# A transformer chain on 8 cores: the key-major masks of the cross-attention all added by TensorE, from bf16 views of one fp32 mask

## Chip, cores and metric

One Trainium2 chip; the program runs on all 8 of its cores, four to a die. The metric is the device time in microseconds (us) of the slowest core, 373.54 us before the change (median of 3 runs, 373.42 to 373.95).

## What is computed

Eight blocks are applied to `x` (2 x 256 tokens x 512), each as `x = x + block(layernorm(x))`: two attention blocks with a state-like write (`L0_xattn`, `L2_xattn`, called `rat` in the kernel), a feed-forward with 4-bit weights and a low-rank part (`L0_ffn`), two cross-attentions to `ctx_1024` (`L1_xattn`, `L3_xattn`), two base-plus-experts layers (`L1_ffn`, `L2_ffn`), and a feed-forward with fake quantisation (`L3_ffn`). The part that the change concerns is the cross-attention of L1, 32 query heads of 16 values over 8 key heads, 256 queries and 512 keys to a batch:

```
scores = jnp.einsum('bsgrd,btgd->bgrst', xq, xk) / math.sqrt(HEAD_DIM)
scores = scores + mask                     # mask: [256 queries, 512 keys], fp32, random
probs = jax.nn.softmax(scores, axis=-1)
out = jnp.einsum('bgrst,btgd->bsgrd', probs, xv)
```

## The kernel before

Each core takes one quarter of the tokens of one batch as its own; the stages up to the first mixture (`rat(0)`, `feed0`, `cross`, `mixture(0)`) are computed by each core for all 256 tokens of its batch, since the later attention needs them, and the stages after that mostly for the core's own tokens. There is no planner: every engine has its instruction stream written out by hand, and the streams meet in semaphores (`pe.wait_ge(*px_ok(0, n))` waits until the n-th event of that name). All loads are issued by SP (`_(sp)`, from line 448) on one queue, in the order written, and SP's own waits hold back everything behind them. TensorE (PE) is kept busy with filler matmuls where it would wait (`keep_warm`, `keep_warm_until`, line 528).

**The cross-attention stage** (PE `cross`, from line 957; ACT, from line 1560; DVE, from line 2021; POOL, from line 2398). Scores are made twice. Query-major: `score(m, h)` (line 981) puts 128 queries x 512 keys in PSUM, DVE adds the mask `mask_q` and takes the row maximum in one instruction (`maximum`, line 2018); 64 of these, 6 steps (`AHEAD`) ahead of their use. Key-major: for step j (32 of them: unit u = j // 4 of 4 heads, key tile kt = j % 4), PSUM banks 2 * (j % 2) and the next hold 128 keys x 2 x 512. Here the mask is put in first, then `key(j, h)` (line 1006) adds the products less the maximum on top (`start=False`), ACT takes the exponential of both banks (`exps`, line 1602), and `values(j)` (line 1023) multiplies with the values, four 32-column groups side by side. PE's order within step j is: mask matmuls of j (line 994), `values(j - 2)`, a turn of queries at s = 0 or s = 3 (line 971; s = j % 4) or of outputs at s = 2 in every second unit (line 1032), then `both(j + 6, j)`, the two scores and the two keys in pairs; in the last six steps the keys stand alone.

Where the mask comes from depends on j:

- even j: PE, `key_masks(j)`: eight bf16 matmuls 128x32 by 128x512 with `ident3`, a stack of identities, whose 128 rows hold the mask's bf16 part (rows 0 to 31), its bf16 remainder (64 to 95) and the remainder of that (96 to 127), so that their sum is the fp32 value. These parts, `mask3`, are made in the first attention from `mst`, an fp32 copy of two of the four key tiles: one ACT copy and, on DVE, a copy and three calls of `mask_parts` (lines 1287 to 1289, called at lines 1824 to 1826 and in the loop of the maxima, line 1834).
- odd j up to 27: ACT copies `maskk` into both banks (`key_mask`, after `exps`); PE's `key` waits for it (`mk_ok`).
- j = 29 and 31: DVE copies it, one bank at a time (line 2063), after `px_ok(j - 1)`.

**Loads.** Order on SP: `x`, `pos`, the weights of `rat(0)`, three loads of the context (the last is `ctxo`, line 465), the 8 loads of `mst` (line 470), `gq`, `uq`, `dq` of `feed0`, `mask_q`, `maskk`, `mask_o` and small ones. Then SP waits until the mask parts are done (`m3_ok`), as `gAraw` and its like lie where `mst` was. `mix_weights(0)` (`mw`, `mB`) follows in the same place after `al_ok` and `fb_ok`, then the weights of `rat(1)`, then `wg` and `wu` after `d_ok`. On POOL, `context_high` (line 2300) waits for `ctxo` and stands ahead of the reciprocal roots of the first read (lines 2238 and 2239), on which DVE (line 1762) and then PE (line 573) wait.

**feed0** (PE from line 870, lines 894, 902, 910, 919): 11 tiles f of the hidden layer. DVE has three instructions a tile (lines 1988, 1992, 1995), with waits for ACT between them; POOL one (line 2386), whose result PE's `low_down(f)` and `down(f)` use two tiles later.

## Time and profile before

| | us |
|---|---|
| median of 3 runs (lowest, highest) | 373.54 (373.42, 373.95) |
| profiled execution: span of its slowest core, core 5 | 371.5 |
| spans of the eight cores | 369.1 to 371.5 |
| busy in that span: PE / DVE / ACT / POOL | 337.3 / 215.5 / 187.7 / 86.9 |
| chain that ended last, shares: PE / DVE / ACT / issue / POOL / DMA | 58% / 22% / 5% / 5% / 4% / 3% |

For the profiled execution the page gives the span from the first to the last instruction and no other time of its own; the median of the runs lies 2.0 us above that span. The span can be read in stages by the lines: the first `rat` up to 91 us, `feed0` to 144 us, the cross-attention to 218 us, the first mixture to 238 us, the second `rat` to 292 us, the second mixture, the second cross-attention to 336 us, and the last feed-forward. PE's busy time includes fillers (line 528: 107.3 us), so its share says little; the chain and the gaps between starts say more. All times in the rows are us from the start of the span, unless marked ns.

### The profile page before, as it was taken

To read this page: it belongs to the slowest core of one execution; us is meant where nothing else is said; L and a number is where in the kernel's file an instruction comes from. 1 tells how busy PE (TensorE), PEld (TensorE's weight loads), DVE (VectorE), ACT (ScalarE), POOL (GpSimd) and SP (SyncE) were. 2 spreads that over 40 slices of the span, in tenths; PEclk is the share of its full clock that TensorE was granted. 3 is DMA by queue.
4 is the path that set the end of the run, shared out by engine and by line. 5 is a ranking of instruction groups with operands and counts; after the bars stand their busy time and mean duration, and the time that the engine had idled before them with its cause. 6 is when DMAs were issued, how large, how long until landed. Compare 5 with 4: busy or idle time off the path is not lost.

```text
span 371.5 us, 5965 instructions; the slowest of 8 cores (369.1 to 371.5 us)
## 1 busy us (share of the span) xinstructions
PE 337.3 (91%) x2230; PEld 218.1 (59%) x2230; DVE 215.5 (58%) x593; ACT 187.7 (51%) x325; POOL 86.9 (23%) x164
## 2 busy tenths in 40 slices
PE   6699989998899999999999979998998788998986
PEld 5477746756699976544444436675655545566344
DVE  4458938759454547777777454566351656865131
ACT  1567566559364551589999831265424105752010
POOL 3260426565512222200110126220030500001000
PEclk9969999999999999999999999999999999999999
DMA  7999994005000004994000000220000191000000
GB/s 179 218 335 327 316 244 108 0 19 183 0 2 0 2 0 150 298 328 162 2 0 3 2 0 2 83 117 3 0 2 0 39 305 54 0 3 3 0 0 16
DMA packets 11893, 32.51 MB, mean 88 GB/s; under 512 B 996, under 2 KB 4724, under 8 KB 11352
## 3 DMA queue, kind: packets, MB, share of 16 engines
q1 hardware_dynamic: 11864, 32.13, 29.1%
q8 instruction: 18, 0.29, 0.3%
q14 instruction: 11, 0.09, 0.1%
HBM read 32.00 MB, written 0.13 MB: 86 GB/s over the span
## 4 chain that ended last, share of the span: by engine, by line
PE 58%; DVE 22%; ACT 5%; issue 5%; POOL 4%; DMA 3%; SPq 1%; DVEq 0%; POOLq 0%; ACTq 0%
PE ps L528 8%; PE ps L894 5%; PE ps L981 4%; PE ps L1213 3%; DMA ctxo<-in_ctxo 3%; PE ps L1023 3%; PE ps L919 3%; PE ps L1113 2%; PE ps L971 2%; POOL rstd L2239 2%; PE ps L994 2%; PE ps L810 2%; PE ps L1234 2%; PE ps L1098 2%; PE ps L1167 2%
## 5 line engine op out<-in xcount | busy, mean ns | idle before, releaser
L528 PE MATMUL ps<-identr 128*128 128x512 f32 x351 | 107.3, 430 | 12.2 <-DVE x L1926 3.1
L528 PEld LDWEIGHTS ps<-identr 128*128 128x128 f32 x351 | 62.2, 195 | 34.7 <-DVE x L1926 3.9
L2018 DVE CUSTOM_DVE_ANT_0 junk<-ps,mask_q 128x512 bf16<-128x512 f32 x64 | 41.3, 688 | 14.1 <-PE ps L981 14.0
L1602 ACT ACTIVATE px<-ps 128x1024 f32<-128x1024 f32 x32 | 32.7, 1021 | 4.3 <-PE ps L1006 3.1
L981 PE MATMUL ps<-kx,qt 64*128 64x512 f32 x64 | 24.6, 464 | 0.9
L1006 PE MATMUL ps<-qm,kx 64*128 64x512 f32 x64 | 24.4, 467 | 0.1
L1023 PE MATMUL ps<-px,vx 128*32 128x256 f32 x256 | 19.9, 385 | 0.5 <-ACT px L1602 0.5
L1295 ACT ACTIVATE xnT<-ps 128x512 f32<-128x512 f32 x10 | 6.0, 598 | 25.0 <-PE ps L540 25.0
L2238 POOL TENSOR_SCALAR ve<-mv 128x1 f32<-128x1 f32 (+2 forms) x20 | 5.0, 251 | 57.8 <-DVE mv L1705 45.2
L981 PEld LDWEIGHTS ps<-kx,qt 64*128 64x128 f32 x64 | 10.0, 184 | 13.3 <-issue 6.5
L2283 POOL TENSOR_TENSOR u<-sp 128x384 f32<-128x384 f32 x6 | 5.8, 974 | 47.3 <-DVE sp L1901 47.3
L1295 ACT ACTIVATE ps<-maskk 128x1024 f32<-128x1024 f32 x14 | 14.4, 1029 | 3.7 <-DVE qst L2018 3.3
L2386 POOL TENSOR_TENSOR hl<-gp,hh 128x256 fp32r<-128x256 f32 (+1 forms) x11 | 8.1, 735 | 30.5 <-ACT hh L1295 30.5
L2104 DVE CUSTOM_DVE_ANT_0 ps<-ps,mask_o 128x512 f32<-128x512 f32 x16 | 11.1, 700 | 5.2 <-PE ps L1098 5.0
L1295 ACT ACTIVATE lgu<-ps 128x512 f32<-128x512 f32 (+1 forms) x11 | 6.6, 599 | 14.8 <-PE ps L902 14.8
L2239 POOL TENSOR_TENSOR rstd<-ve,powc 128x1 f32<-128x1 f32 (+2 forms) x20 | 13.6, 679 | 1.7
L1988 DVE SCALAR_TENSOR_TENSOR gp<-ps,gsc,lgu 128x256 f32<-128x256 f32 (+1 forms) x11 | 5.3, 484 | 14.3 <-ACT lgu L1295 14.3
L1654 ACT ACTIVATE sx<-ps,xmin 128x512 f32<-128x512 f32 x16 | 11.0, 688 | 4.7 <-DVE xmin L2104 4.4
L1305 ACT ACTIVATE ynT<-ps,rw 128x128 f32<-128x128 f32 x18 | 7.0, 454 | 10.6 <-PE ps L573 10.5
L2394 POOL CAST mh<-qst 128x8 fp32r<-128x8 f32 x8 | 1.5, 192 | 46.5 <-DVE qst L2018 46.5
L2271 POOL TENSOR_SCALAR_AFFINE_SELECT p<-p 128x256 f32<-128x256 f32 x16 | 7.4, 485 | 19.0 <-ACT p L1411 19.0
L1023 PEld LDWEIGHTS ps<-px,vx 128*32 128x32 f32 x256 | 6.3, 109 | 9.3 <-issue 4.7
(349 smaller groups left out, 762.4 us busy)
## 6 DMA issues: line engine op xcount, KB each, us to landing
wg<-in_wg SPq DMA_DIRECT2D x2, 1792.0 KB, 15.8
wu<-in_wu SPq DMA_DIRECT2D x2, 1792.0 KB, 25.1
wdn<-in_wd SPq DMA_DIRECT2D x2, 1792.0 KB, 13.8
mw<-in_mw SPq DMA_DIRECT2D x2, 1552.0 KB, 8.0
dq<-in_dq SPq DMA_DIRECT2D x1, 2816.0 KB, 33.2
gq<-in_gq SPq DMA_DIRECT2D x1, 2752.0 KB, 16.3
uq<-in_uq SPq DMA_DIRECT2D x1, 2752.0 KB, 24.2
rw<-in_rw SPq DMA_DIRECT2D x2, 1275.0 KB
```

The costliest lines, as they stand in the source:

```text
L528: pe.matmul(ps[:, bank, :].rearrange("p (n q) -> p n q", q=P), identr[:, :], identr[:, :].unsqueeze(1).broadcast_to([P, 4, P]), start=True ...
L894: pe.matmul(ps[0:w, MBANK[f % 2], m * T:(m + 1) * T], v(n)[:, c, fs], v(part)[:, c, :], start=(c == 0 and p == 0), stop=(c == DC - 1 and p ...
L919: mm = pe.matmul(ps[:, DBANK[t], :], v(part)[0:w, f, columns(t)], v("di")[0:w, f, :], start=(f == 0 and p == 0), stop=(f == F0 - 1 and p = ...
L981: pe.matmul(ps[:, score_bank(m, h), :], v("qt%d" % (u % 2))[rows(h), p * S + qt * P:p * S + (qt + 1) * P], kx[rows(h), u // 2, :], start=T ...
L1006: return pe.matmul(ps[:, 2 * (j % 2) + h, :], kx[rows(h), u // 2, columns(kt)], v("qm%d" % (u % 2))[rows(h), :], start=False, stop=True, s ...
L1023: mm = pe.matmul(ps[s0:s0 + SLOT, 6, 0:S], vx[:, kt, u // 2 * 2 + h, :], v("px%d" % (j % 4))[:, h, p * S:(p + 1) * S], start=(kt == 0), st ...
L1213: mm = pe.matmul(ps[own, 2 * m + blk, 0:W3], v("xqT")[:, c, own], v(name)[:, c, at:at + W3], start=(c == 0), stop=(c == DC - 1), skip_grou ...
L1295: return act.activation(dst, src, ACT.Copy, bias=bias, scale=scale)
L1602: act.activation(v("px%d" % (j % 4))[:, :, :], ps[:, bank:bank + 2, :], ACT.Exp).then_inc(px_ok.sem, 1)
L2018: dve.tensor_tensor_reduce(v("junk")[:, i % 2, :], ps[:, bank, :], mask, 1.0, -3.0e38, ALU.add, ALU.max, place).then_inc(xm_ok.sem, 1)
L2104: dve.tensor_tensor_reduce(ps[:, i % 3, :], ps[:, i % 3, :], v("mask_o")[:, :], -1.0, 3.0e38, ALU.add, ALU.min, v("xmin")[:, i:i + 1]).the ...
L2239: return pool.tensor_tensor(rstd[:, i:j], ve[:, i:j], v("powc")[:, 0:j - i], ALU.pow)
```

## The change

`mask3` becomes one fp32 tile of all four key tiles, `[128, 16, 256]`, loaded four times over into the four groups of 32 partitions. TensorE reads only the upper halves of its words, through a bf16 view with a step of two elements (`mask_top`). The remainders are made in place: DVE subtracts the view from the words on rows 64 to 127, POOL does so once more on rows 96 to 127, in 8 pieces of 2 x 256 columns, each after the instructions of a tile f < 8 of `feed0`. `mst`, `maskk`, the ACT copies, the DVE copies, `mask_parts` and the ACT copy of the parts are gone; `key_masks(j)` is issued for every j. The load of the mask takes the place of `mix_weights(0)` on SP, and that moves behind the weights of `rat(1)`, ahead of `wg` and `wu`, into memory of its own.

```diff
-VMASKS = [j for j in range(1, NJ, 2) if j >= NJ - KT]
-AMASKS = [j for j in range(1, NJ, 2) if j not in VMASKS]
+MCOLS = KT * PERKT
+MCHUNKS = 8
+MCHUNK = MCOLS // MCHUNKS
...
-    main = lay(mix, ("mw", [P, MPN], F32), ("mB", [P, D], F32), ("hs", [P, NT, ER], F32), ("hsT", [P, T], F32))
-    assert lay(mix, ("mst", [P, KTP * PERKT, S], F32)) <= main
+    main = lay(mix, ("mw1", [P, MPN], F32), ("mB1", [P, D], F32), ("hs", [P, NT, ER], F32), ("hsT", [P, T], F32))
+    assert lay(mix, ("mask3", [P, MCOLS, S], F32)) <= main
...
+    end = max(end, lay(own, ("mw0", [P, MPN], F32), ("mB0", [P, D], F32)))
...
+        def mask_top(rows, c0, c1):
+            return v("mask3")[rows, c0:c1, :].bitcast(BF16).rearrange("p c (q b) -> p c q b", b=2)[:, :, :, 1]
...
-            for r in range(P // SLOT):
-                rows = slice(r * SLOT, (r + 1) * SLOT)
-                for u in range(KTP):
-                    sp.dma_start(v("mst")[rows, u * PERKT:(u + 1) * PERKT, :], a["maskT"][2 * u * P:(2 * u + 1) * P, :]
-                                 .rearrange("(c i) q -> i c q", i=SLOT)).then_inc(mst_in.sem, 16)
...
-            sp.dma_start(v("maskk")[:, :, :], a["maskT"].rearrange("(u n p) q -> p u n q", n=2, p=P)[:, :, 1, :])\
-              .then_inc(small_in.sem, 16)
...
-            sp.wait_ge(*m3_ok(0, 1))
...
             sp.wait_ge(*al_ok(0, 1))
             sp.wait_ge(*fb_ok(0, 2))
-            mix_weights(0)
+            for r in range(P // SLOT):
+                sp.dma_start(v("mask3")[r * SLOT:(r + 1) * SLOT, :, :], a["maskT"].rearrange("(c i) q -> i c q", i=SLOT))\
+                  .then_inc(mask_in.sem, 16)
...
             sp.wait_ge(*d_ok(0, NT))
+            mix_weights(0)
...
                     for h in range(2):
-                        for c in range(P // SLOT):
+                        for c in range(PERKT):
                             pe.matmul(ps[c * SLOT:(c + 1) * SLOT, 2 * (j % 2) + h, :].rearrange("p (n q) -> p n q", n=2),
-                                      v("ident3")[:, :], v("mask3")[:, kt // 2 * PERKT + c:kt // 2 * PERKT + c + 1, :]
+                                      v("ident3")[:, :], mask_top(slice(0, P), kt * PERKT + c, kt * PERKT + c + 1)
                                       .broadcast_to([P, 2, S]), start=True, stop=False, skip_group_check=True)
...
-                    if j in VMASKS:
-                        pe.wait_ge(*mkv_ok(0, 2 * VMASKS.index(j) + h + 1))
-                    elif kt % 2:
-                        pe.wait_ge(*mk_ok(0, AMASKS.index(j) + 1))
...
-                pe.wait_ge(*m3_ok(0, 1))
+                pe.wait_ge(*m3_ok(0, MCHUNKS))
...
-                    if 0 < j < NJ and s % 2 == 0:
+                    if 0 < j < NJ:
                         key_masks(j)
...
-        def mask_parts(e, step, full, part, at):
-            mid, low = slice(P // 2, P), slice(P - SLOT, P)
-            step(e.tensor_tensor(v(full)[mid, at, :], v(full)[mid, at, :], v(part)[mid, at, :], ALU.subtract))
-            step(e.tensor_copy(v(part)[mid, at, :], v(full)[mid, at, :]))
-            step(e.tensor_tensor(v(part)[low, at, :], v(full)[low, at, :], v(part)[low, at, :], ALU.subtract))
+        def mask_rest(e, rows, i):
+            part = v("mask3")[rows, i * MCHUNK:(i + 1) * MCHUNK, :]
+            return e.tensor_tensor(part, part, mask_top(rows, i * MCHUNK, (i + 1) * MCHUNK), ALU.subtract)
...
-                act_copy(v("mask3")[:, PERKT:, :], v("mst")[:, PERKT:, :]).then_inc(mhi_ok.sem, 1)
...
-                    if j + 2 in AMASKS:
-                        act.wait_ge(*px_ok(0, j + 1))
-                        key_mask(j + 2)
...
-                act.wait_ge(*small_in(0, 48))
-                act.wait_ge(*xm_ok(0, 8))
-                key_mask(1)
...
-                first = slice(0, PERKT)
-                dve.wait_ge(*mst_in(0, 128))
-                step(dve.tensor_copy(v("mask3")[:, first, :], v("mst")[:, first, :]))
-                mask_parts(dve, step, "mst", "mask3", first)
...
-                        mask_parts(dve, step, "mst", "mask3", slice(at, at + PERKT // 2))
...
                     dve.tensor_tensor(gp, gp, up, ALU.mult).then_inc(hp_ok.sem, 1)
+                    if f < MCHUNKS:
+                        if f == 0:
+                            dve.wait_ge(*mask_in(0, 64))
+                        mask_rest(dve, slice(P // 2, P), f).then_inc(m2_ok.sem, 1)
...
-                    if j in VMASKS:
-                        dve.wait_ge(*px_ok(0, j - 1))
-                        for h in range(2):
-                            dve.tensor_copy(*mask_of(j, h, h + 1)).then_inc(mkv_ok.sem, 1)
...
+                    if f < MCHUNKS:
+                        pool.wait_ge(*hl_ok(0, f + 1))
+                        pool.wait_ge(*m2_ok(0, f + 1))
+                        mask_rest(pool, slice(P - SLOT, P), f).then_inc(m3_ok.sem, 1)
+                        pool.wait_ge(*m3_ok(0, f + 1))
```

The tile `lgu0` of `feed0` moves to other memory with this, and the second mixture reads `mw1` and `mB1`.

## Rows read from the trace of the kernel before

**Rows 1.** Stretches of the cross-attention; columns PE, PEld, DVE, ACT, POOL busy, clock, DMA.

```profile
164.00:172.00 8.00, 7.89 (x86) 3.49 (x88) 5.88 (x19) 7.74 (x11) 0.40 (x2) 1.00 0.88 319
```

**Rows 2.** Timeline of PE, steps j = 8 to 10: start us, us, instructions.

```profile
173.01 0.50 PE L981 MATMUL ps<-kx,qt 64*128 64x512 f32 x1
...
173.68 0.64 PE L1023 MATMUL ps<-px,vx 128*32 128x256 f32 x8
...
174.30 0.50 PE L981 MATMUL ps<-kx,qt 64*128 64x512 f32 x1
...
174.91 0.49 PE L981 MATMUL ps<-kx,qt 64*128 64x512 f32 x1
...
175.34 0.61 PE L994 MATMUL ps<-mask,ident 128*32 128x512 bf16 x8
```

**Rows 3.** Timeline of DVE in the same steps: the two maxima of one step.

```profile
173.55 0.69 DVE L2018 CUSTOM_DVE_ANT_0 junk<-ps,mask_q 128x512 bf16<-128x512 f32 x1 [0.92 <-PE ps L981]
...
174.16 0.69 DVE L2018 CUSTOM_DVE_ANT_0 junk<-ps,mask_q 128x512 bf16<-128x512 f32 x1
```

**Rows 4.** Timelines of the last six steps: PE from j = 26, DVE, ACT.

```profile
205.40 0.61 PE L994 MATMUL ps<-mask,ident 128*32 128x512 bf16 x8
...
205.85 0.60 PE L1023 MATMUL ps<-px,vx 128*32 128x256 f32 x8
...
206.38 0.66 PE L1032 MATMUL ps<-identr,ox 128*128 128x128 f32 x4
...
206.97 0.50 PE L1006 MATMUL ps<-qm,kx 64*128 64x512 f32 x2
...
207.40 0.64 PE L1023 MATMUL ps<-px,vx 128*32 128x256 f32 x8
...
210.21 1.29 DVE L2063 COPY ps<-maskk 128x512 f32<-128x512 f32 x2 [2.41 <-ACT px L1602]
...
215.00 1.02 ACT L1602 ACTIVATE px<-ps 128x1024 f32<-128x1024 f32 x1 [0.49 <-PE ps L1006]
```

**Rows 5.** Timelines at the start of the first attention: DVE, then PE.

```profile
28.50 0.69 DVE L1825 CAST mask<-mst 128x1024 bf16<-128x1024 f32 x1
...
32.46 1.95 DVE L1834 TENSOR_REDUCE qks<-ps 128x2 f32<-128x256 f32 x4
...
31.18 0.50 PE L658 MATMUL ps<-kT,qT 32*128 32x128 f32 x4
...
32.47 1.89 PE L528 MATMUL ps<-identr 128*128 128x512 f32 x7
...
34.47 0.44 PE L668 MATMUL ps<-identr,qks 128*128 128x128 f32 x2
```

**Rows 6.** The first read: timelines of DVE and POOL, then two stretches.

```profile
15.27 0.32 DVE L1754 BATCH_NORM_AGGREGATE mv<-stats 128x2 f32<-128x6 f32 x3
...
16.51 0.61 POOL L2300 CAST ch<-ctxo 128x512 fp32r<-128x512 f32 x1 [8.75 <-DMA ctxo<-in_ctxo]
...
17.00:19.00 2.00, 0.13 (x1) 0.00 (x0) 0.67 (x3) 0.17 (x1) 1.83 (x5) 0.67 1.08 187
...
21.00:23.00 2.00, 2.00 (x8) 1.71 (x7) 0.00 (x0) 1.66 (x6) 1.89 (x6) 0.50 1.01 407
```

**Rows 7.** Timelines: SP, DVE and POOL in feed0, DVE's subtraction in the attention.

```profile
80.77 0.33 SPq L455 DMA_DIRECT2D mw<-in_mw  x1
...
103.92 0.43 DVE L1995 TENSOR_TENSOR gp<-gp,up 128x256 f32<-128x256 f32 x1 [0.16 <-ACT gp L1555]
...
114.53 0.48 DVE L1988 SCALAR_TENSOR_TENSOR gp<-ps,gsc,lgu 128x256 f32<-128x256 f32 x1 [1.40 <-ACT lgu L1295]
...
115.73 0.69 DVE L1995 TENSOR_TENSOR gp<-gp,up 128x256 f32<-128x256 f32 x1 [0.32 <-ACT gp L1555]
...
115.40 0.74 POOL L2386 TENSOR_TENSOR hl<-gp,hh 128x256 fp32r<-128x256 f32 x1 [2.54 <-ACT hh L1295]
...
37.78 0.69 DVE L1287 TENSOR_TENSOR mst<-mst,mask 64x512 f32<-64x512 f32 x1
```

More of the change, by code:

```diff
@@ L128, in sbuf_map @@
               ("sel", [P, SLOT], F32), ("iota8", [P, E], F32), ("powc", [P, 16], F32),
-              ("mask_q", [P, QT, S2], F32), ("mask3", [P, KTP * PERKT, S], BF16), ("maskk", [P, KTP, S], F32),
-              ("mask_o", [P, S2], F32),
+              ("mask_q", [P, QT, S2], F32), ("mask_o", [P, S2], F32),
               ("cq", [P, S], F32R), ("omax", [P, NH // COPIES], F32), ("pick", [P, NT, P], F32),
@@ L187, in sbuf_map @@
     quant = max(quant, end)
-    assert lay(at["hs"], ("lgu0", [P, 2 * T], F32)) <= main
     lay(at["xnT"], ("us", [P, 2, T], F32R), ("ug", [P, 2, T], F32), ("udh", [3 * R0, T], F32R), ("udf", [3 * R0, T], F32))
@@ L212, in sbuf_map @@
     assert lay(mix, ("sx", [P, 4, S2], F32)) <= main
+    end = max(end, lay(own, ("mw0", [P, MPN], F32), ("mB0", [P, D], F32)))
     lay(top, ("ident0", [P, P], F32), ("causal0", [P, P], F32))
-    end = max(end, lay(top, ("dBraw", [3 * R0, D], F32), ("dB", [3 * R0, D], F32R)))
+    end = max(end, lay(top, ("dBraw", [3 * R0, D], F32), ("dB", [3 * R0, D], F32R), ("lgu0", [P, 2 * T], F32)))
     assert lay(at["wl"], ("dAraw", [P, F0, R0], F32), ("dBlo", [R0, D], F32R)) <= at["wd"]
@@ L245, in program @@
         ctx_in = signal("ctx_in", 16 * 3)
-        mst_in = signal("mst_in", 16 * 8)
-        small_in = signal("small_in", 16 * 3)
+        mask_in = signal("mask_in", 16 * 4)
+        small_in = signal("small_in", 16 * 2)
         own_in = signal("own_in", 16 * 3)
@@ L267, in program @@
         ctxT_ok = signal("ctxT_ok", 1)
-        mhi_ok = signal("mhi_ok", 1)
-        m3_ok = signal("m3_ok", 1)
+        m2_ok = signal("m2_ok", MCHUNKS)
+        m3_ok = signal("m3_ok", MCHUNKS)
         mv_ok = signal("mv_ok", *NORMS)
@@ L376, in program @@
         xk_ok = signal("xk_ok", NJ, NPAIR)
-        mk_ok = signal("mk_ok", len(AMASKS), len(ACOPIES))
-        mkv_ok = signal("mkv_ok", 2 * len(VMASKS), len(VCOPIES))
+        mk_ok = signal("mk_ok", 0, len(ACOPIES))
+        mkv_ok = signal("mkv_ok", 0, len(VCOPIES))
         px_ok = signal("px_ok", NJ, NPAIR)
@@ L454, in mix_weights @@
             def mix_weights(k):
-                sp.dma_start(v("mw")[:, :], a["mw%d" % k]).then_inc(mix_in.sem, 16)
-                sp.dma_start(v("mB")[:, :], a["mB%d" % k]).then_inc(mix_in.sem, 16)
+                sp.dma_start(v("mw%d" % k)[:, :], a["mw%d" % k]).then_inc(mix_in.sem, 16)
+                sp.dma_start(v("mB%d" % k)[:, :], a["mB%d" % k]).then_inc(mix_in.sem, 16)
             sp.dma_start(x[:, 0:NT, :], a["x"].rearrange("(t p) d -> p t d", p=P)).then_inc(x_in.sem, 16)
@@ L1160, in mixture @@
                 units, j = range(len(TILES[k])), [3, 5][k]
-                base = v("mw")[:, 0:DC * D].rearrange("p (c n) -> p c n", c=DC)
-                ag = v("mw")[:, MP["ag"][0]:MP["ag"][1]].rearrange("p (c n) -> p c n", c=DC)
+                base = v("mw%d" % k)[:, 0:DC * D].rearrange("p (c n) -> p c n", c=DC)
+                ag = v("mw%d" % k)[:, MP["ag"][0]:MP["ag"][1]].rearrange("p (c n) -> p c n", c=DC)
                 xj = [3, 6][k]
@@ L1180, in expert_product @@
                 def expert_product(u):
-                    pe.matmul(ps[:, u, :], v("hsT")[:, columns(u)], v("mB")[:, :], start=False, stop=True)\
+                    pe.matmul(ps[:, u, :], v("hsT")[:, columns(u)], v("mB%d" % k)[:, :], start=False, stop=True)\
                       .then_inc(base_ok.sem, 1)
@@ L1391, in attend_all @@
                 keys([PAIRS - 1])
-                act.wait_ge(*mst_in(0, 128))
-                act_copy(v("mask3")[:, PERKT:, :], v("mst")[:, PERKT:, :]).then_inc(mhi_ok.sem, 1)
                 act.wait_ge(*vx_ok(0, 1))
@@ L1592, in turn_m @@
                     act_copy(v("qm%d" % (u % 2))[:, :], ps[:, 7, :]).then_inc(qM_ok.sem, 1)
-                def key_mask(j):
-                    act_copy(*mask_of(j, 0, 2)).then_inc(mk_ok.sem, 1)
                 def exps(j):
@@ L1836, in attend_all @@
                     ins.then_inc(max_ok.sem, 1)
-                    if half and 0 < g < NG - 1:
-                        dve.wait_ge(*mhi_ok(0, 1))
-                        at = PERKT + (g - 1) * PERKT // 2
-                        mask_parts(dve, step, "mst", "mask3", slice(at, at + PERKT // 2))
-                dve.sem_inc(m3_ok.sem, 1)
                 for g in range(NG - 3, NG):
@@ L2050, in cross @@
                 ins.then_inc(ql_ok.sem, 1)
-                dve.wait_ge(*small_in(0, 48))
+                dve.wait_ge(*small_in(0, 32))
                 for m in range(AHEAD):
@@ L2431, in mixture @@
                 t0, t1 = TILES[k][0], TILES[k][-1] + 1
-                bias = v("mw")[:, MP["b"][0]:MP["b"][1]].unsqueeze(1).broadcast_to([P, t1 - t0, D])
+                bias = v("mw%d" % k)[:, MP["b"][0]:MP["b"][1]].unsqueeze(1).broadcast_to([P, t1 - t0, D])
                 pool.tensor_tensor(x[:, t0:t1, :], x[:, t0:t1, :], bias, ALU.add).then_inc(xb_ok.sem, 1)
```

4 lines of the change are left out of this document (removed).

## The prediction

> **What bounds the kernel now.** I read the chain that ended last first: PE 58%, DVE 22%, ACT 5% of the span. The change touches four places, and each is read from its own stage.
>
> In the cross-attention all three engines look full: in 8 us PE is busy 7.89 us, ACT 7.74 us, at a granted clock of 1.00, the upper of the two levels (2.4 GHz) [rows 1]. Busy time alone doesn't say who paces whom, so I read the starts. PE's instructions follow each other without a gap except in one place of each unit of four steps: the second pair of step j = 9 starts at 174.91, 0.61 us after the first at 174.30, though the pairs of step 8 and what follows them take 0.67 us together, so about 0.34 us each [rows 2]. What it waited for is DVE: the maximum of the step before ends at 174.16 + 0.69 = 174.85 [rows 3]. No mask copy of ACT ends late anywhere in these steps. So PE paces this loop by its own work, with one wait on DVE of about 0.3 us to a unit; ACT is nearly full and yet not what is waited for. The last steps are different: no scores are left to do, and PE waits for DVE's mask copies and for the exponentials [rows 4].
>
> In the first attention DVE goes from the last `qks` straight into the mask parts at 28.50 and reaches the first maxima only at 32.46, while the first scores have been there since 31.18 + 0.50 = 31.68 [rows 5]. In the first read POOL stands at `ctxo`, whose landing lets it go on at 16.51; DVE had the statistics for it at 15.27 + 0.32 = 15.59 [rows 6]. In `feed0` PE runs without gaps, and DVE waits 1.40 us and POOL 2.54 us to a tile [rows 7].
>
> **The change, part by part.** The profile has a span of 371.5 us; the median of the runs, 373.54 us, is 2.0 us above it. I take these 2.0 us as what lies around the span and unchanged, and add the differences to the median.
>
> *Masks of the odd steps on PE.* A set of eight mask matmuls takes 205.85 - 205.40 = 0.45 us from its start to the next instruction's [rows 4]. There are 16 new sets. I place them:
> - s = 1 (j = 5, 9, 13, 17, 21): a set falls just ahead of the wait on DVE. For j = 9: masks at 173.68, values at 174.13, which take 0.53 us, the first pair at 174.66, the second at 175.00 (DVE was done at 174.85), and the masks of j = 10 at 175.34, where they start now [rows 2, 3]. Cost: 0. Step 1 lies in the prologue, where PE waits for DVE's maxima in the same way: 0.
> - s = 3 (j = 3, 7, 11, 15, 19, 23): here a turn lies between the pairs, DVE is idle for 0.92 us before the next maxima [rows 3], and nothing hides the set: 6 x 0.45 = 2.70 us.
> - j = 25: without a turn in front the wait on DVE is shorter. Of the 0.45 us some 0.3 us are covered: 0.15 us.
> - the last six steps: masks 6 x 0.45, values 6 x 0.53, an output turn and a query turn 2 x 0.59, keys 6 x 0.43 come to 9.64 us [rows 4], if PE waits for nothing; each exponential (1.02 us) then has over 1 us between its key and the mask set or the values that wait for it, and the DVE copies with their idle time of 2.41 us are gone. Now it is 215.00 - 205.40 = 9.60 us to the last exponential. So the removed stall pays for the three sets: +0.1 us with the handover.
>
> Sum for this stage: 2.95 us. What is taken off ACT (14 copies) and DVE (4) is taken off engines that nobody waits for until the tail. PE's new wait, `px_ok(j - 1)` for odd j, is for the exponential of two steps back, and that one is started before the step between them: nothing.
>
> *The step of two in the view.* No row shows a bf16 operand read so. From below it costs what a packed one does, 0.45 us a set; from above twice that, if every word is fetched for half its use. The nearest rows are the fillers and scores, which stream 4-byte words at 512 columns in some 0.23 us (seven fillers in 1.89 us, [rows 5]), so a step of 4 bytes is no slower for one stream; four column groups that each read so are not shown. I take 0.45 us, as these rows are the nearest. The Trainium skill, page "SBUF — State Buffer", section "Door 1: The DMA port swizzle", says that accesses to the same 16-byte line run at full rate if a line is hit at least twice; this view hits each line four times, which speaks for the lower price. No run here shows it.
>
> *First attention.* DVE's mask work of 3.96 us, from 28.50 to 32.46, goes. The maxima of both halves (1.95 us) then end at about 33.7, as the second scores are there at 32.47, and not at 32.46 + 1.95 = 34.41. PE has seven fillers from 32.47 to 34.36 that it issues by 34.1 [rows 5], so its turn starts at 34.1, not 34.47: -0.35 us. Bounds: 0 and -0.75 us (32.46 - 31.71). The later parts lay in the loop of the maxima, which PE paces; they and the ACT copy give nothing.
>
> *First loads.* The 8 loads of `mst` stand behind `ctxo` on the queue, but the 16 DMA engines don't finish together, and `mst` runs on some while `ctxo` is still on others. In 17 to 19 us the queue moves 187 GB/s; when `gq` has taken over, 407 GB/s [rows 6]. With `gq` in place of `mst` I expect the tail of `ctxo` to be faster. The gain is bounded by 16.51 + 0.61 - 15.59 = 1.5 us until POOL's root can start, plus up to 1 us, since PE idles through 17 to 19 us and its clock is at the lower level (0.50, 1.2 GHz) in 21 to 23 us [rows 6]; from below 0, even slightly late if the longer packets are worse neighbours. I take -0.9 us. The Trainium skill, same page and section, says that 32 partitions reach only 8 of the 16 ports, which `mst`, loaded in slices of 32 partitions, would suffer from; the two rates agree with that, and by it the gain would lie in the upper part of the bounds.
>
> *feed0.* The mask is issued at 80.77 (where `mw` was) and DVE needs it after 103.92 + 0.43: 23.6 us for 2 MB, where 187 GB/s need 11 us [rows 6, 7]. Eight times DVE gets a subtraction of 64x512, 0.69 us, into an idle time of 1.40 us, and POOL one of 32x512, at most twice its 0.74 us for 256 columns, into 2.54 us [rows 7]. Behind DVE's stand the next tile's instructions, behind POOL's the next `hl`; both have room: 0. `mix_weights(0)` is now issued near the end of `feed0`, at 144 us, and needed by the mixture after 218 us: 0; it puts `wg` and `wu` back by 1.8 MB, some 6 us, and they are needed by the last feed-forward only: 0.
>
> Sum: 2.95 - 0.35 - 0.9 = +1.7 us, 375.2 us.
>
> **The rivals.**
> - *ACT paces the cross-attention* (faster). For it: ACT 7.74 of 8 us [rows 1]. Then the sets of s = 3 would go into time that PE now spends waiting, and only 0.2 us of the stage's price is left: 0.2 - 0.35 - 0.9 = -1.05, 372.5 us. Against it: PE's starts leave no gap at s = 3. It decides if a unit after the change is no longer than before. Chance 0.12.
> - *The start gives back all* (no change). The landing of `ctxo` no longer matters and PE's clock holds: -2.5 - 0.5 against 2.95, about 373.5 us. The rates speak for some of it. Chance 0.20.
> - *The view halves the rate* (much slower): 0.45 us more on each of 32 sets, of which the waits on DVE cover little: about +14 us, 389 us. Chance 0.04.
> - *DVE and POOL get in each other's way in feed0* (slower). DVE's product takes 0.43 us alone and 0.69 us beside POOL's `hl` [rows 7]. If all that each does with two operands from SBUF excludes the other, a tile holds 0.43 + 0.69 + 0.74 + 1.48 = 3.3 us, as much as PE's period, and 8 tiles could lose some 0.2 us each: +1.6 us, 376.8 us. The Trainium skill, page "SBUF — State Buffer", section "SBUF: two separate sides", says that the port pair of VectorE and GpSimd is an exclusive lock in such cases; the 0.43 and 0.69 us agree. Against it: `hl` is used two tiles later. Chance 0.06.
> - *As forecast*, 374.3 to 377: 0.58.
>
> **How the numbers follow.** 375.2 us is the likeliest case. The range takes in 2.95 - 0.75 - 2.5 = -0.3 us below, and 2.95 us with no gain at the start and 0.5 us lost in the tail or in `feed0` above: 373.1 to 377.0 us. About 0.2% (0.75 us) is what a measurement of this kernel can tell from no change. Faster by more: 0.12; within it: 0.20; slower: 0.68.
>
> **What would show it.** In the changed profile: 32 sets of mask matmuls, 0.45 us each from start to start; from the masks of s = 0 to those of s = 2 as long as now, from s = 2 to s = 0 longer by 0.45 us; POOL's cast of `ctxo` earlier than 16.51; the first turn of the attention about 0.35 us sooner after its scores; `feed0` with tiles as long as before. I am wrong if a unit doesn't grow, if sets take more than 0.5 us, or if the stages outside these four places move.

## The result and the profile after

The changed kernel takes 379.26 us (median of 4 runs, 378.26 to 380.55) against 373.48 us (4 runs, 373.16 to 373.95): ratio 1.0158, 95% interval 1.0138 to 1.0179, so 5.8 us slower, where 1.7 us was forecast and 377.0 us was the end of the range. The profiled execution took 380.55 us with a span of 378.8 us on its slowest core, 7.3 us above the 371.5 us of before; it is the slowest of the four. The times of the experiments below are ratios to runs of the kernel before on the same chip, executions in which the cores of one die ran at a lower clock than the others left out; four experiments have no such ratio and are read by their traces.

The first view is the spans of the cores, since a late start on one core is enough:

```profile
core 0: 374.6 us, clock 0.991
core 1: 373.8 us, clock 0.995
core 2: 373.7 us, clock 0.995
core 3: 374.8 us, clock 0.995
core 4: 373.3 us, clock 0.995
core 5: 375.6 us, clock 0.991
core 6: 378.8 us, clock 0.986
core 7: 377.0 us, clock 0.982
```

Before, the eight lay within 369.1 to 371.5 us. Every core is slower by 2.9 us or more, and on top the cores now lie 5.5 us apart, not 2.4. These are two causes, and the stages separate them. Starts and spans on the slowest core of each trace, in us:

| | before, core 5 | after, core 6 | difference |
|---|---|---|---|
| span's start to first scores of the first attention | 31.18 | 34.94 | +3.76 |
| first scores to first exponential of the cross-attention | 126.62 | 126.23 | -0.39 |
| first to last exponential | 57.20 | 60.96 | +3.76 |
| last exponential to the end | 156.5 | 156.7 | +0.2 |

After the change the last three rows differ by 0.1 us at most from core to core. The first row is what differs between the cores: 28.6 to 31.2 us before, 29.4 to 34.9 us here.

**The first read**, slowest core (6): timelines of POOL and DVE, then stretches: span of the stretch, busy time of PE, PEld, DVE, ACT and POOL, then the granted clock, the DMA share and GB/s.

```profile
19.82 0.61 POOL L2266 CAST ch<-ctxo 128x512 fp32r<-128x512 f32 x1 [11.28 <-DMA ctxo<-in_ctxo]
...
21.64 2.22 DVE L1738 TENSOR_SCALAR yn<-ps,mv,rstd 128x128 f32<-128x128 f32 x6 [6.00 <-POOL rstd L2205]
```

```profile
17.00:19.00 2.00, 0.00 (x0) 0.00 (x0) 0.00 (x0) 0.00 (x0) 0.00 (x0) 0.86 0.99 281
19.00:21.00 2.00, 0.00 (x0) 0.00 (x0) 0.00 (x0) 0.00 (x0) 1.10 (x3) 0.50 1.00 353
...
25.00:27.00 2.00, 2.00 (x6) 1.61 (x6) 0.00 (x0) 1.82 (x5) 1.94 (x4) 0.50 0.91 311
```

POOL gets `ctxo` at 19.82 and not at 16.51 [rows 6]. All compute engines stand still from 17 to 19 us, and yet the queue moves 281 GB/s, where it moved 187 with `mst` [rows 6]: the bytes flow faster, and the ones that are waited for come later. PE's clock then stays at its lower level past 27 us. The cast is 3.31 us later than in [rows 6], the first scores are 3.76 us later than in [rows 5]. On the other cores the cast starts at 15.1 to 18.5 us (before: 15.2 to 16.7).

**The cross-attention**, core 6, PE from the masks of j = 9 to those of j = 12, start and duration:

```profile
178.40 0.64 PE L992 MATMUL ps<-mask,ident 128*32 128x512 bf16 x8
178.86 0.60 PE L1017 MATMUL ps<-px,vx 128*32 128x256 f32 x8
...
179.74 0.39 PE L979 MATMUL ps<-kx,qt 64*128 64x512 f32 x1
180.06 0.64 PE L992 MATMUL ps<-mask,ident 128*32 128x512 bf16 x8
...
182.31 0.64 PE L992 MATMUL ps<-mask,ident 128*32 128x512 bf16 x8
...
184.56 0.64 PE L992 MATMUL ps<-mask,ident 128*32 128x512 bf16 x8
```

From the masks of j = 9 to those of j = 10 it takes 180.06 - 178.40 = 1.66 us, as the same step did from its values to the same masks, 175.34 - 173.68 [rows 2]: the set of s = 1 is free there, as forecast. A set takes 178.86 - 178.40 = 0.46 us to the next start. From the first to the last exponential (ACT's rows) it is now

```profile
161.17 1.02 ACT L1584 ACTIVATE px<-ps 128x1024 f32<-128x1024 f32 x1 [0.60 <-PE ps L1000]
...
222.13 1.02 ACT L1584 ACTIVATE px<-ps 128x1024 f32<-128x1024 f32 x1 [0.41 <-PE ps L1000]
```

60.96 us, where it was 215.00 [rows 4] less 157.80:

```profile
157.80 1.02 ACT L1602 ACTIVATE px<-ps 128x1024 f32<-128x1024 f32 x1 [0.59 <-PE ps L1006]
```

57.20 us. So this stage costs 3.76 us, not 2.95, between the two slowest cores; core by core it is 3.6 to 3.7 us (57.20 to 57.25 us on all cores before, 60.85 to 60.96 now).

**The first attention and feed0**, core 6: PE at the first scores, DVE's first maxima, and the split of the mask beside the products:

```profile
34.94 0.49 PE L656 MATMUL ps<-kT,qT 32*128 32x128 f32 x4
...
37.94 0.38 PE L666 MATMUL ps<-identr,qks 128*128 128x128 f32 x2
...
35.48 1.95 DVE L1806 TENSOR_REDUCE qks<-ps 128x2 f32<-128x256 f32 x4 [3.59 <-PE ps L656]
...
107.30 0.42 DVE L1961 TENSOR_TENSOR gp<-gp,up 128x256 f32<-128x256 f32 x1 [0.16 <-ACT gp L1540]
107.75 0.69 DVE L1276 TENSOR_TENSOR mask<-mask 64x512 f32<-64x512 f32 x1
...
109.51 0.74 DVE L1961 TENSOR_TENSOR gp<-gp,up 128x256 f32<-128x256 f32 x1 [0.16 <-ACT gp L1540]
110.28 1.42 DVE L1276 TENSOR_TENSOR mask<-mask 64x512 f32<-64x512 f32 x1
...
110.05 1.11 POOL L1276 TENSOR_TENSOR mask<-mask 32x512 f32<-32x512 f32 x1
```

DVE takes the maxima 0.05 us after the first scores end, and the turn follows their start by 3.00 us, not 34.47 - 31.18 = 3.29 [rows 5]. In `feed0` a subtraction that overlaps POOL's takes 1.42 us in place of 0.69, and the product beside POOL's work 0.74 in place of 0.42. From PE's first product with `gi` to DVE's `udh` it takes 39.0 us on the slowest core before and here: the idle time held it.

### The profile page after: what moved, and what is told of

It reads as the page before. It is cut to its first block, busy times and chain, and to the rows that moved or that the text cites. A ratio compares the mean times of both kernels' runs of the same rounds, so it can differ in the third digit from the quotient of the medians.

```text
span 378.8 us, 6214 instructions; the slowest of 8 cores (373.3 to 378.8 us)
## 1 busy us (share of the span) xinstructions
PE 342.7 (90%) x2358; PEld 221.9 (59%) x2358; DVE 216.4 (57%) x587; ACT 174.7 (46%) x310; POOL 94.6 (25%) x172
## 4 chain that ended last, share of the span: by engine, by line
PE 63%; DVE 19%; ACT 5%; DMA 4%; POOL 4%; issue 3%; SPq 1%; DVEq 0%; POOLq 0%; ACTq 0%
PE ps L526 8%; PE ps L892 5%; PE ps L992 5%; DMA ctxo<-in_ctxo 4%; PE ps L979 4%; PE ps L1017 4%; PE ps L1207 3%; PE ps L917 2%; PE ps L1107 2%; PE ps L969 2%; POOL rstd L2205 2%; PE ps L1000 2%; PE ps L808 2%; PE ps L1228 2%; PE ps L1092 2%
## 5 line engine op out<-in xcount | busy, mean ns | idle before, releaser
L526 PEld LDWEIGHTS ps<-identr 128*128 128x128 f32 x351 | 62.4, 196 | 34.9 <-DVE x L1892 3.9
L1988 DVE CUSTOM_DVE_ANT_0 junk<-ps,mask_q 128x512 bf16<-128x512 f32 x64 | 41.3, 688 | 18.5 <-PE ps L979 18.4
L1584 ACT ACTIVATE px<-ps 128x1024 f32<-128x1024 f32 x32 | 32.8, 1024 | 13.1 <-PE ps L1000 12.0
L979 PE MATMUL ps<-kx,qt 64*128 64x512 f32 x64 | 22.8, 455 | 0.1
L1000 PE MATMUL ps<-qm,kx 64*128 64x512 f32 x64 | 22.1, 464 | 0.0
L992 PE MATMUL ps<-mask,ident 128*32 128x512 bf16 x256 | 20.5, 395 | 0.0
L1292 ACT ACTIVATE ynT<-ps,rw 128x128 f32<-128x128 f32 x18 | 7.0, 454 | 14.8 <-PE ps L571 14.7
L1806 DVE TENSOR_REDUCE qks<-ps 128x2 f32<-128x256 f32 (+1 forms) x16 | 8.1, 553 | 7.5 <-PE ps L656 7.3
L1017 PEld LDWEIGHTS ps<-px,vx 128*32 128x32 f32 x256 | 7.5, 108 | 8.1 <-ACT px L1584 1.3
L1738 DVE TENSOR_SCALAR yn<-ps,mv,rstd 128x128 f32<-128x128 f32 x18 | 6.4, 405 | 10.1 <-POOL rstd L2205 9.9
## 6 DMA issues: line engine op xcount, KB each, us to landing
wg<-in_wg SPq DMA_DIRECT2D x2, 1792.0 KB, 19.9
uq<-in_uq SPq DMA_DIRECT2D x1, 2752.0 KB, 29.4
```

The costliest lines, as they stand in the source:

```text
L526: pe.matmul(ps[:, bank, :].rearrange("p (n q) -> p n q", q=P), identr[:, :], identr[:, :].unsqueeze(1).broadcast_to([P, 4, P]), start=True ...
L979: pe.matmul(ps[:, score_bank(m, h), :], v("qt%d" % (u % 2))[rows(h), p * S + qt * P:p * S + (qt + 1) * P], kx[rows(h), u // 2, :], start=T ...
L992: pe.matmul(ps[c * SLOT:(c + 1) * SLOT, 2 * (j % 2) + h, :].rearrange("p (n q) -> p n q", n=2), v("ident3")[:, :], mask_top(slice(0, P), k ...
L1000: return pe.matmul(ps[:, 2 * (j % 2) + h, :], kx[rows(h), u // 2, columns(kt)], v("qm%d" % (u % 2))[rows(h), :], start=False, stop=True, s ...
L1017: mm = pe.matmul(ps[s0:s0 + SLOT, 6, 0:S], vx[:, kt, u // 2 * 2 + h, :], v("px%d" % (j % 4))[:, h, p * S:(p + 1) * S], start=(kt == 0), st ...
L1584: act.activation(v("px%d" % (j % 4))[:, :, :], ps[:, bank:bank + 2, :], ACT.Exp).then_inc(px_ok.sem, 1)
```

## The experiments

Two things had to be told apart: what the sixteen sets cost and where, and why `ctxo` comes late. The rival to the second is that the slowest core is slow for another reason.

### The first loads: hold, spacer

```diff
+            sp.wait_ge(*ctx_in(0, 48))
             for i, name in enumerate(("gq", "uq")):
```

> The changed kernel, with one wait more on SyncE's queue: gq, uq and dq are issued only when the context loads (ctxo among them) have landed. Theory (gq directly behind ctxo delays the tail of ctxo on some cores, 19.8 us against 16.7 us on the slowest core, and costs some 3 us there): ctxo is cast at 15 to 16.5 us on every core, the spans of all cores lie within 1.5 us, and the time falls from 379.3 to 375.5 to 376.8 us. Rival (the late start of the slowest core has another cause, or the late gq costs as much in the conversions of feed0): 378.5 us or more.

Measured: 1.0068 (1.0040 to 1.0097), so 2.5 us above before and 3.2 us below the changed kernel. `ctxo` is cast at 13.3 to 14.7 us on all cores, earlier than expected. The time agrees, but the spans don't: they still lie between 371.0 and 375.4 us. The stretches of the fastest and of a slow core, 3 and 5, and PE's row on core 5:

```profile
9.00:11.00 2.00, 1.12 (x10) 0.74 (x9) 0.33 (x3) 1.08 (x2) 0.00 (x0) 1.00 0.98 286
...
17.00:19.00 2.00, 1.84 (x11) 1.30 (x12) 0.99 (x3) 1.52 (x5) 1.94 (x4) 1.00 1.04 421
21.00:23.00 2.00, 1.99 (x19) 1.75 (x17) 1.93 (x6) 1.23 (x5) 0.87 (x3) 1.00 0.99 272
```

```profile
9.00:11.00 2.00, 0.18 (x2) 0.00 (x0) 0.00 (x0) 0.60 (x1) 0.00 (x0) 1.00 0.89 265
13.00:15.00 2.00, 2.00 (x12) 2.00 (x10) 1.76 (x11) 1.97 (x6) 0.35 (x1) 0.50 0.11 33
21.00:23.00 2.00, 2.00 (x8) 1.65 (x7) 0.00 (x0) 1.66 (x6) 1.66 (x4) 0.50 0.99 297
```

```profile
11.37 0.27 PE L546 MATMUL ps<-identr,rw 128*8 128x128 f32 x1 [2.19 <-DMA wl<-in_rrow]
```

On core 3 PE is busy for 1.12 us of 9 to 11 us, waits 0.88 us for its first weights (`rw`, `wl`), and its clock stays at the upper level. On core 5 it is busy for 0.18 us of that stretch, waits 2.19 us, and its clock then stands at the lower level (0.50) from 13 to beyond 21 us. The first scores start at 27.12 us on core 3 and at 30.71 us on core 5, and the 3.6 us between them are those between the two spans. Of these, 1.3 us are there at the cast of `ctxo` (13.34 and 14.65 us); the lower clock can account for the other 2.3 us. Why those weights land later on some cores no run here tells.

The same wait in the kernel before, ahead of `mst`:

```diff
+            sp.wait_ge(*ctx_in(0, 48))
             for r in range(P // SLOT):
                 rows = slice(r * SLOT, (r + 1) * SLOT)
```

> The kernel before, with the same wait between ctxo and the mst loads. Theory (every load behind ctxo that is issued while ctxo is in flight competes with it; gq does so more than mst): ctxo is cast up to 1 us sooner than at 16.5 us, and the time is 372.5 to 373.5 us. Rival (the mst loads cost ctxo nothing, and the wait only puts mst and gq back by 2 us): 373.5 to 375 us.

Measured: 1.0156 (1.0112 to 1.0200), worse than both. `ctxo` is cast at 13.7 to 14.3 us, so that half held; what I had not seen is who waits behind. With `mst` between the wait and `gq`, ScalarE stands 5.13 us before its first conversion, in the middle of the attention (core 5):

```profile
33.77 1.35 ACT L1296 ACTIVATE gi<-gq 128x1376 fp32r<-128x1376 int32 x1 [5.13 <-DMA gq<-in_gq]
```

In the changed kernel with the wait (core 5 too), `gq` was issued at 14.61 us and the same instruction ran at 30.58 us without a wait; here `gq` is issued at 17.46 us. PE idles for 1.92 us of 31 to 34 us and for 1.45 us of the next three, and its clock falls again:

```profile
34.00:37.00 3.00, 1.55 (x10) 1.21 (x10) 0.00 (x0) 2.21 (x3) 0.11 (x1) 0.78 1.01 334
37.00:40.00 3.00, 3.00 (x12) 1.91 (x11) 2.45 (x5) 0.78 (x1) 0.67 (x2) 0.50 0.95 283
```

From the first scores to PE's first product with `gi` it takes 77.6 us on this core, where it was 68.4 us before: 9.2 us more, of which the wait is 5.13 us. So `gq` can be held, but not by much more.

```diff
+            for r in range(P // SLOT):
+                rows = slice(r * SLOT, (r + 1) * SLOT)
+                for u in range(2):
+                    sp.dma_start(v("mst")[rows, u * PERKT:(u + 1) * PERKT, :], a["maskT"][2 * u * P:(2 * u + 1) * P, :]
+                                 .rearrange("(c i) q -> i c q", i=SLOT)).then_inc(mst_in.sem, 16)
             for i, name in enumerate(("gq", "uq")):
...
+            sp.wait_ge(*mst_in(0, 128))
             sp.dma_start(v("gAraw")[:, :, :], a["gA"]).then_inc(raw_in.sem, 16)
```

> The changed kernel, with the eight mst loads of the kernel before back in their old place on the queue, into memory that nobody reads; the raw loads of feed0 wait for their landing. Theory (the eight loads kept gq away from ctxo by 7.7 us of issue time): ctxo lands as in the kernel before, and the time falls by 2 to 3 us to 376 to 377.2 us. Rival (the later ctxo comes from something else in the change): no change, 378.5 us or more.

Measured: 1.0098 (1.0068 to 1.0128), 377.1 us by the ratio, 2.1 us below the changed kernel; the cast is at 15.6 to 17.5 us. Loads that nobody reads make this kernel faster: the theory's upper end.

### The first loads: place, and size of packets

In the kernel before, `gq` alone moved ahead of the `mst` loads:

```diff
+            sp.dma_start(v("gq")[:, :, :], a["gq"].rearrange("(c p) i -> p c i", p=P)).then_inc(q_in[0].sem, 16)
             for r in range(P // SLOT):
...
-            for i, name in enumerate(("gq", "uq")):
-                sp.dma_start(v(name)[:, :, :], a[name].rearrange("(c p) i -> p c i", p=P)).then_inc(q_in[i].sem, 16)
+            sp.dma_start(v("uq")[:, :, :], a["uq"].rearrange("(c p) i -> p c i", p=P)).then_inc(q_in[1].sem, 16)
```

> The kernel before with one thing moved: gq is issued directly behind ctxo, the eight mst loads behind gq. Theory (it is gq's place alone that delays ctxo): ctxo is cast at up to 18 to 20 us on the slowest core and 1 to 3 us later than in the kernel before on most, with packets of gq moved while ctxo's are still open; mst lands after 28.5 us and delays the first maxima as well. Rival (the delay needs another part of the change): ctxo is cast at 15.2 to 16.7 us as before.

Measured: 1.0421 (1.0366 to 1.0476, from two executions). With no other part of the change in the kernel, the cast moves from 15.2 to 16.7 us to 15.5 to 18.6 us. On the slowest core it is at 18.64 us, as expected; on five of the eight it is 1.4 to 3.2 us later than before, on the others within 0.4 us. The much larger loss is the second half of the expectation, `mst` behind 2.8 MB (core 1; DVE idles 7.85 us and starts 10 us later than in [rows 5]); what else it holds up no run splits:

```profile
18.64 0.61 POOL L2300 CAST ch<-ctxo 128x512 fp32r<-128x512 f32 x1 [9.82 <-DMA ctxo<-in_ctxo]
```

```profile
38.56 0.69 DVE L1825 CAST mask<-mst 128x1024 bf16<-128x1024 f32 x1 [7.85 <-DMA mst<-in_maskT]
```

Then the changed kernel with smaller packets in `gq`'s place:

```diff
-            for i, name in enumerate(("gq", "uq")):
-                sp.dma_start(v(name)[:, :, :], a[name].rearrange("(c p) i -> p c i", p=P)).then_inc(q_in[i].sem, 16)
+            for k in range(4):
+                part = slice(k * I0 // 4, (k + 1) * I0 // 4)
+                sp.dma_start(v("gq")[:, :, part], a["gq"].rearrange("(c p) i -> p c i", p=P)[:, :, part]).then_inc(q_in[0].sem, 16)
+            sp.dma_start(v("uq")[:, :, :], a["uq"].rearrange("(c p) i -> p c i", p=P)).then_inc(q_in[1].sem, 16)
```

> The changed kernel with gq loaded by four transfers of a quarter of the columns each, so that its packets are of 1376 bytes in place of 5504; same bytes, same place on the queue. Theory (on an engine that still has packets of ctxo, these take turns with packets of the next transfer, so that the price of each is the duration of its neighbour, about 0.27 us at 5504 bytes and 0.1 us at 1024): ctxo is cast at 15 to 17.5 us on all cores, as with mst behind it. Rival (what counts are the bytes that all cores ask for at once): 15 to 20 us as in the changed kernel.

Measured: 1.0070 (1.0045 to 1.0096), 3.2 us below the changed kernel; the cast is at 14.3 to 16.1 us, earlier than in the kernel before. The records of the packets that the queue moved, counted from the traces by stretch (bytes: count, mean ns), show the same on one core of each. The packets of 512 bytes are those of the three context loads, of which `ctxo` is the last:

```
               12 to 14 us             14 to 16 us            16 to 18 us           18 to 20 us
before, 5      512: 423, 38            512: 70, 52            1024: 379, 84         1024: 123, 99
               1024: 189, 88           1024: 321, 97          5504: 9, 416          5504: 54, 372
after, 6       512: 166, 34            512: 81, 62            512: 40, 72           512: 27, 52
               5504: 95, 238           5504: 84, 287          5504: 87, 325         5504: 113, 272
quarters, 0    512: 221, 37            512: 71, 43            1376: 402, 79         1376: 444, 72
               1376: 358, 64           1376: 335, 79
```

Behind `mst` or the quarters the last packets of `ctxo` are gone by 16 us. Behind the long packets they trickle from 14 us on, 47 down to 9 in each us, until 19.4 us, though a single one takes 72 ns at most in the mean of a stretch. Over all eight cores the changed kernel had moved 101 to 345 packets of `gq` before the last of `ctxo`, the kernel before none. The rival that the total rate decides falls: from 11 to 17 us all cores together move 2.26 TB/s with the quarters and 2.42 TB/s in the changed kernel, 7% more, and in the run with the odd masks copied (below) it was 2.15 TB/s in 15 to 17 us with casts as late as 19.9 us. Another rival stands. SP's issue of the four quarters takes 8.90 us on core 0, that of `gq` in one 1.88 us, so that `uq` is issued at 14.28 us in place of 6.96 us. The edit changes the length of the packets and, with it, how many bytes are already queued behind `ctxo`; no run changes one of them alone.

The Trainium skill, page "DMA: Bandwidth & Descriptors", section "Queues, rings and completion order", says that each engine consumes what one queue gives it in the queue's order, and that completion is still not first in, first out for the engine that issued the transfers. The rows agree with the second: packets of transfers issued later ran before the earlier one was through. By the first, the packets of `ctxo` start ahead of those of `gq` on their own engine, and my picture of packets that take turns on one engine would be wrong. The records name no engine, so the mechanism stays open. What is shown is that `gq` in one transfer of 5504-byte packets behind `ctxo` delays it, and that the same bytes in four transfers of 1376-byte packets delay it no more than `mst` did.

### The cross-attention, by sets

> The changed kernel, with the masks of the odd steps copied again by ScalarE and VectorE from a small fp32 mask, as in the kernel before; all else as changed. Theory (the sixteen sets cost 3.6 us in the cross-attention, 0.65 us more than I had forecast, and nothing else): the time from the first to the last exponential falls from 60.9 to 57.3 us, and the time to 375.3 to 376.3 us. Rival (the 0.65 us comes from another part, as the wider view of the even steps): 57.8 us or more there.

> With the wait ahead of gq, only the masks of s = 3 up to j = 27 are copied by ScalarE; those of s = 1 and of the last odd steps stay on TensorE. First to last exponential, by the forecast's steps (s = 1 free, s = 3 at 0.45 us each, 7 sets): 60.9 less 3.2, 57.7 us. By the rival (the wait on VectorE was covered only in part by the set of s = 1, and TensorE now paces every step): 58.0 to 58.5 us, as each set of s = 1 keeps 0.05 to 0.15 us.

> With the wait ahead of gq, TensorE issues no mask sets for s = 1 (j = 1, 5, ..., 25), and nobody else adds these masks: the scores of those key tiles go unmasked. First to last exponential, by the forecast (the sets of s = 1 lie in the wait on VectorE): as with them, 60.5 to 60.9 us, and a gap comes back at the second pair of s = 1. By the rival (the s = 1 sets cost too, about 0.1 us each): 59.8 to 60.4 us. If they cost as much as the others, 57.7 us.

> With the wait ahead of gq, the moving operand of all mask sets is 256 packed bf16 values (the bytes of the identity) in place of every second bf16 value of the mask, so that the masks are not added. By the forecast (a step of two costs nothing): a set still takes 0.46 us from start to start and the cross-attention 60.9 us. Rival (part of the 0.65 us that I missed is the view): sets of 0.43 to 0.45 us and 60.2 us or less.

The edits, in this order, the last three on top of the wait ahead of `gq`; where steps are copied, `maskk` and the copies of ScalarE (and VectorE) are those of the kernel before:

```diff
+VMASKS = [j for j in range(1, NJ, 2) if j >= NJ - KT]
+AMASKS = [j for j in range(1, NJ, 2) if j not in VMASKS]
...
-                    if 0 < j < NJ:
+                    if 0 < j < NJ and j not in AMASKS + VMASKS:
```

```diff
+VMASKS = []
+AMASKS = [j for j in range(3, NJ - KT, KT)]
...
-                    if 0 < j < NJ:
+                    if 0 < j < NJ and j not in AMASKS + VMASKS:
```

```diff
+                def bare(j):
+                    return j % KT == 1 and j < NJ - KT
...
+                    if bare(j):
+                        return
...
-                                     start=False, stop=True, skip_group_check=True)
+                                     start=bare(j), stop=True, skip_group_check=True)
```

```diff
-                                      v("ident3")[:, :], mask_top(slice(0, P), kt * PERKT + c, kt * PERKT + c + 1)
+                                      v("ident3")[:, :], identr[:, :].bitcast(BF16).unsqueeze(1)
```

Differences of the starts of ACT's exponentials, us (the heads are numbers of steps; one core each; the cores of one run agree within 0.2 us). The wait ahead of `gq` doesn't touch this stage: with the odd masks copied it takes 57.54 us without the wait and 57.54 us with it.

| | 0 to 3 | 3 to 5 | 5 to 21 | 21 to 25 | 25 to 31 | all |
|---|---|---|---|---|---|---|
| before | 6.45 | 3.89 | 30.66 | 6.75 | 9.46 | 57.20 |
| all odd copied | 6.46 | 3.91 | 30.86 | 6.81 | 9.50 | 57.54 |
| s = 3 copied | 6.69 | 3.92 | 31.03 | 7.00 | 9.28 | 57.91 |
| s = 1 left out | 6.91 | 3.90 | 32.51 | 7.24 | 9.74 | 60.30 |
| packed | 7.12 | 3.89 | 32.43 | 7.36 | 9.59 | 60.39 |
| after | 7.17 | 3.92 | 32.70 | 7.42 | 9.74 | 60.96 |

- *All odd copied*: 1.0071 (1.0041 to 1.0100), 3.1 us below the changed kernel. It takes back 3.42 of the 3.76 us, and the time falls into the range of the theory; the stage itself, 57.54 us, lies between the theory's 57.3 and the rival's 57.8 us. The other 0.34 us stay with the even sets, whose view is the new one. The 0.2 us after the last exponential go as well (156.5 us again).
- *s = 3 copied* takes back 3.05 us for 7 sets, 0.42 to 0.48 us at each place: the 0.45 us of the forecast. The stage is at 57.91 us, between the 57.7 us of the forecast and the rival's 58.0.
- *s = 1 left out* takes back 0.66 us, 0.09 us a set. The stage is at 60.30 us, below the 60.5 to 60.9 us of the forecast and in the range of the rival by which these sets cost too. The places say where: in the four units from 5 to 21 it is 0.19 us for four sets, so that these were nearly free, and the wait on DVE is back in their place:

```profile
171.44 0.50 PE L980 MATMUL ps<-kx,qt 64*128 64x512 f32 x1
...
172.05 0.50 PE L980 MATMUL ps<-kx,qt 64*128 64x512 f32 x1
172.48 0.64 PE L998 MATMUL ps<-mask,ident 128*32 128x512 bf16 x8
```

  the second pair starts 0.61 us after the first, as in [rows 2]. The rest is j = 25 (0.18 us, forecast 0.15) and j = 1 (0.26 us, forecast 0).
- *Packed* takes back 0.57 us over the 31 sets after the first exponential, 0.018 us each. The stage, 60.39 us, lies between the forecast's 60.9 and the rival's 60.2 us; a set is in the rival's range:

```profile
170.75 0.61 PE L993 MATMUL ps<-identr,ident 128*32 128x512 bf16 x8
171.19 0.60 PE L1018 MATMUL ps<-px,vx 128*32 128x256 f32 x8
```

  0.44 us from start to start, and 0.61 us long, against 0.46 and 0.64. The kernel before, which reads packed values too, has 0.44 us. The step of two costs 4 to 5%, not nothing and not double.

### Both parts taken back, and a version that beats both kernels

The wait ahead of `gq` and the copied odd steps together:

> Both parts taken back that the runs so far charge: gq, uq and dq wait for the context loads, and the masks of the odd steps are copied by ScalarE and VectorE again. What is left of the change is the split during feed0, and with it a first attention free of mask work. Theory (the first loads and the sixteen sets are all that the change loses, and they add): 376.0 us less 3.4 us is 372.6 us, just below the kernel before. Rival (the wait's gain on ctxo is lost again on cores whose clock falls, or the two overlap): 373.5 us or more. First to last exponential: 57.5 us by both.

Its profiled execution has spans of 368.1 to 371.3 us. Two executions, of 372.97 and 373.06 us, stand beside one of 373.94 us of the kernel before. They lie between the theory's 372.6 and the rival's 373.5 us, and the expectation in time is not settled by so few; the cross-attention takes 57.54 us, as expected. Six of the eight spans are below 369 us. On core 2 (371.3 us) it takes 71.2 us from the first scores to the first product with `gi`, 3.1 us more than on the others, and DVE waits there:

```profile
DVE cq L1842 <- DMA gsc<-in_gsc: 4.7, 1, 4.7
```

That is 4.7 us of DVE for the last small load, issued behind `dq` and held back with it. Hence the next, with the same edits and `cq`, `pick` and `gsc` between `gq` and `uq`:

```diff
             sp.dma_start(v("gq")[:, :, :], a["gq"].rearrange("(c p) i -> p c i", p=P)).then_inc(q_in[0].sem, 16)
+            sp.dma_start(v("cqraw")[:, :], a["cq"]).then_inc(own_in.sem, 16)
+            sp.dma_start(v("pick")[:, :, :], a["pick"].rearrange("(t p) q -> p t q", p=P)).then_inc(own_in.sem, 16)
+            sp.dma_start(v("gsc")[:, :, :], a["gsc"]).then_inc(own_in.sem, 16)
             sp.dma_start(v("uq")[:, :, :], a["uq"].rearrange("(c p) i -> p c i", p=P)).then_inc(q_in[1].sem, 16)
```

> As the run with the wait ahead of gq and the odd masks copied, but with the small loads of the own part (cq, pick, gsc) issued between gq and uq in place of last, because gsc landed up to 4.7 us after VectorE asked for it there on one core. Theory: no core loses time between the attention and feed0; the spans are 368 to 371 us, the time 371.5 to 372.7 us, faster than the kernel before. Rival (other loads come late, or a lower clock costs the same on one of the eight cores anyway): 373 us or more.

Measured: 0.9954 (0.9925 to 0.9983), 371.8 us by the ratio: 1.7 us faster than the kernel before, 7.5 us faster than the changed one. By the medians of the same runs, 372.81 and 373.57 us, the gain is 0.8 us; the interval leaves room for both. Seven spans are 367.4 to 369.2 us, and one is left, core 3 at 371.1 us with a clock of 0.986:

```profile
core 1: 367.4 us, clock 1.000
core 2: 368.8 us, clock 0.995
core 3: 371.1 us, clock 0.986
```

What it keeps of the change is the split in `feed0`, with `mst` and DVE's 3.96 us gone from the start. The same without a wait, with these three and the three mask loads moved ahead of `gq`, in `mst`'s place:

```diff
+            sp.dma_start(v("mask_q")[:, :, :], a["mask"].rearrange("(t p) s -> p t s", p=P)).then_inc(small_in.sem, 16)
...
+            sp.dma_start(v("gsc")[:, :, :], a["gsc"]).then_inc(own_in.sem, 16)
             for i, name in enumerate(("gq", "uq")):
```

> The same gain sought without a wait: odd masks copied, and all small loads (the three masks, cq, pick, gsc, in rows of 0.5 to 1 KB) issued between ctxo and gq, where mst was. Theory (packets of 1 KB and less behind ctxo cost it little): ctxo is cast at 15 to 17 us, and the time is 372.5 to 373.5 us, as the kernel before or 0.3 us less. Rival (they cost ctxo as much as gq does): 375 us or more.

Measured: 0.9978 (0.9957 to 1.0000), cast at 14.5 to 16.9 us: about 0.8 us faster than before by the ratio, at the edge of what can be told. Its interval overlaps that of the run ahead, so whether the wait adds something to the order is not shown. Two of these loads (`mask_q` and `mask_o`) move in packets of 2048 bytes, not of 1 KB at most as I had written; behind them `ctxo` is there about as early as behind `mst`.

## Why the prediction was wrong

The step that failed is the one on the **first loads**. It read that `mst` ran on some engines while `ctxo` was still open on others, and the rates of 187 and 407 GB/s, and took from them that `gq` would be the better neighbour: -0.9 us. The term was wrong in sign. On the slowest core of the profiled execution `ctxo` came 19.82 - 16.51 = 3.31 us later, and the first scores 3.76 us later. At the medians, 5.8 us less the 3.76 us of the cross-attention leave some 2 us for the rest of the kernel, where the forecast had -1.25. The wait ahead of `gq` (3.2 us back), the spacer (2.1 us back) and `gq` moved alone in the kernel before show that it is the place of `gq`. A rate is bytes per time over all engines; what POOL waits for is the last packet of one transfer, and `gq` behind it raised the first and delayed the second. My bound on this side, "even slightly late if the longer packets are worse neighbours", named what happened and gave it no price. With quarter packets the kernel is only 2.6 us (0.70%) above before, less than the cross-attention's 3.76: there the gain that I expected of the start and the first attention does appear, about 1.1 of 1.25 us. So there was something to gain at the start, as forecast; `gq` in the place of `mst`, loaded as it was, cost this and 2 us more.

Point by point:
- *PE paces the cross-attention*: right; the rival by which ACT paces it falls. Units of s = 0 to s = 3 grew by (32.70 - 30.66) / 4 = 0.51 us, forecast 0.45.
- *s = 1 free, s = 3 at 0.45 us*: near enough in the loop (0.05 and 0.42 us a set from 5 to 21), j = 25 too (0.18 us, forecast 0.15). The set of step 1 cost 0.26 us: in the prologue the wait that I counted on covers it only in part.
- *The view*: taken at nothing; it costs 0.57 us, so the full rate that the 16-byte lines spoke for isn't quite reached (0.46 against 0.44 us a set). With step 1 this is 0.83 us, about what the term of 2.95 us lacked (3.76). Here the mechanism was right and the size was off.
- *Last six steps*: +0.28 us (9.46 to 9.74), forecast 0.1; 0.15 of it is the view (9.59 packed).
- *First attention*: 3.29 to 3.00 us from the first scores to the turn, -0.29 us, forecast -0.35. It stays in the time: from the first scores to the first exponential the slowest core takes 0.39 us less.
- *The rest*: taken as unchanged; from the last exponential to the end it is 0.2 us more, and this goes with the sets of the odd steps.
- *feed0*: 0, as forecast, though the instructions do lengthen beside each other as the rival has it (0.69 to 1.42 us); they lay in idle time. The trace of the changed kernel agrees here with what the Trainium skill, page "SBUF — State Buffer", section "SBUF: two separate sides", says of the lock between VectorE and GpSimd: POOL's subtraction ends at 110.05 + 1.11 = 111.16 us, and DVE's, begun at 110.28 us, ends 0.54 us after it, nearly the 0.69 us that it takes alone.
